# Lengths of q and k by transposes and squares in a gated delta-rule stage, with a reordered schedule

## The edit

For every pair and for q and k, PE now transposes the SiLU outputs (16 transposes of 128x128, in four groups of four, each into one bank of `d_pj`), ACT squares each group from the bank into SBUF (four instructions of 128x512 where there were two of 128x1024 from SBUF), which frees the bank, and DVE sums the squares by head (two reductions over 128x1024). The 16 selector products (8 each for q and k) are gone. Uses of `d_pj` go from one to four per pair for this; banks are freed by `squared` for them and by `pj_freed` for the others. In the orders: the first half of the values' projection goes ahead of the key products on PE, and its taps ahead of the weighing on DVE and of the copies on ACT; in even iterations the decay sums come ahead of k's projection on PE and the exponential first on ACT, and DVE does the taps of q and k in a row; squares of q come after the SiLU of k; in odd iterations the exponential stays behind the squares.

```diff
-        head_sel = m.sb("d_head_sel", [P, 2])
...
-        stat, rsq = m.sb("d_stat", [P, NT, 4]), m.sb("d_rsq", [P, NT, 2])
+        ssq, stat = m.sb("d_ssq", [P, 2, NT, 2]), m.sb("d_stat", [P, NT, 2])
...
-                uses.append(("len", p))
+                uses.extend([("sq", p, k) for k in range(4)])
...
-                    uses.append(("len", i + 2))
+                    uses.extend([("sq", i + 2, 0), ("sq", i + 2, 1)])
                 if even and quad >= 1:
                     uses.append(("out", quad - 1, 3))
+                if far:
+                    uses.extend([("sq", i + 2, 2), ("sq", i + 2, 3)])
             uses.extend([("out", QUADS - 1, k) for k in range(4)])
...
+        def freed(eng, count):
+
+            if count > 0:
+                last = order[count - 1]
+                mine = [u for u in order[:count] if (u[0] == "sq") == (last[0] == "sq")]
+                need(eng, "squared" if last[0] == "sq" else "pj_freed", len(mine))
+
+        def taps_done(kind, x):
+
+            return sum(1 for u in order[:use[kind, x, 1] + 1] if u[0] != "sq")
...
-            def lengths(p, t):
-
-                u = use["len", p]
-                need(pe, "squared", 2 * p + t + 1)
-                if t == 0:
-                    need(pe, "pj_freed", u - 1)
-                for n in range(NT):
-                    o = n * 4 + 2 * t
-                    last = nc.tensor.matmul(PJ[:, u % 2, o:o + 2], (sq, sk)[t][:, n * P:(n + 1) * P], head_sel[:], start=True, stop=True)
-                if t == 1:
-                    last.then_inc(s["lengths_done"], 1)
+            def turn_for_lengths(p, k):
+
+                u, (t, half) = use["sq", p, k], divmod(k, 2)
+                need(pe, "silu_done", convs["qk"[t], p] + 1)
+                freed(pe, u - 1)
+                for n in range(4):
+                    toks = slice((4 * half + n) * P, (4 * half + n + 1) * P)
+                    last = nc.tensor.transpose(PJ[:, u % 2, n * P:(n + 1) * P], kq[:, 1 - t, toks], ident[:])
+                last.then_inc(s["qk_turned"], 1)
 
...
-            lengths(0, 0)
-            lengths(0, 1)
+            for k in range(0, 2):
+                turn_for_lengths(0, k)
+            for k in range(2, 4):
+                turn_for_lengths(0, k)
...
                 results = even and quad >= 1
+                first, second = VCH * quad + (2 if even else 3), VCH * quad + 4
                 if inner:
+                    project("v", first, 0)
                     pairs(j, 0)
                 y_stage(i)
                 if inner:
                     pairs(j, 1)
-                first, second = VCH * quad + (2 if even else 3), VCH * quad + 4
-                if inner:
-                    project("v", first, 0)
                 z_stage(i)
                 if inner:
                     project("v", first, 1)
@@ -1620,21 +1628,24 @@
                 o_stage(i, 1)
                 if far:
                     project("q", j + 1, 1)
+                if even and far:
+                    decay_sums(j + 1)
                 if inner:
                     v_turn(j, 1)
                 if even:
                     if far:
                         project("k", j + 1, 0)
                         project("k", j + 1, 1)
-                        decay_sums(j + 1)
                     if results:
                         out_proj(quad - 1, 2)
                     if far:
-                        lengths(j + 1, 0)
+                        turn_for_lengths(j + 1, 0)
+                        turn_for_lengths(j + 1, 1)
                     if results:
                         out_proj(quad - 1, 3)
                     if far:
-                        lengths(j + 1, 1)
+                        turn_for_lengths(j + 1, 2)
+                        turn_for_lengths(j + 1, 3)
                 else:
                     if far:
                         gate_proj(quad + 1, 0)
@@ -1644,10 +1655,12 @@
                         gate_proj(quad + 1, 2)
                     o_turn(quad, 0)
                     if far:
-                        lengths(j + 1, 0)
                         gate_proj(quad + 1, 3)
-                        lengths(j + 1, 1)
+                        turn_for_lengths(j + 1, 0)
+                        turn_for_lengths(j + 1, 1)
                         decay_sums(j + 1)
+                        turn_for_lengths(j + 1, 2)
+                        turn_for_lengths(j + 1, 3)
...
             def squares(p, t):
-                need(act, "silu_done", convs["qk"[t], p] + 1)
                 need(act, ("w_done", "d_done")[t], 2 * p - 2)
-                nc.scalar.activation((sq, sk)[t], kq[:, 1 - t], ACT.Square).then_inc(s["squared"], 1)
+                for half in range(2):
+                    k = 2 * t + half
+                    need(act, "qk_turned", 4 * p + k + 1)
+                    nc.scalar.activation((sq, sk)[t][:, half * 512:(half + 1) * 512], PJ[:, use["sq", p, k] % 2, :], ACT.Square).then_inc(s["squared"], 1)
 
             def decays(p):
                 need(act, "decay_summed", p + 1)
@@ -1724,9 +1739,9 @@
                 nc.scalar.activation(decay.rearrange("p (a u) t -> p a (u t)", a=2), A[:], ACT.Exp).then_inc(s["decay_ready"], 1)
 
             def k_root(p):
-                need(act, "pj_freed", freed_by("len", p))
+                need(act, "stat_ready", p + 1)
                 need(act, "vn_ready", 2 * p)
-                nc.scalar.activation(root[:], stat[:, :, 2:4], ACT.Sqrt).then_inc(s["root_ready"], 1)
+                nc.scalar.activation(root[:], stat[:], ACT.Sqrt).then_inc(s["root_ready"], 1)
 
...
                 j, quad, even = i + 1, i // 2, i % 2 == 0
                 inner, far = j < GP, j + 1 < GP
                 first, second = VCH * quad + (2 if even else 3), VCH * quad + 4
+                if inner:
+                    tap("v", first, 0)
                 x32_even(i)
                 y_copy(i)
                 if not even:
                     o_root(i - 1)
                 if inner:
-                    tap("v", first, 0)
                     tap("v", first, 1)
                 u_copy(i, 0)
                 if not even and far:
@@ -1862,27 +1878,27 @@
                     o_root(i)
                 if even:
                     if far:
+                        decays(j + 1)
                         silu("q", j + 1)
                         tap("k", j + 1, 0)
-                        squares(j + 1, 0)
                         tap("k", j + 1, 1)
                         silu("k", j + 1)
+                        squares(j + 1, 0)
                         squares(j + 1, 1)
-                        decays(j + 1)
                 else:
                     if far:
                         gate_silu(quad + 1, 0)
                         silu("q", j + 1)
                         tap("k", j + 1, 0)
                         gate_silu(quad + 1, 1)
-                        squares(j + 1, 0)
                         tap("k", j + 1, 1)
                         gate_silu(quad + 1, 2)
                     ot_copy(quad, 0)
                     if far:
                         silu("k", j + 1)
+                        gate_silu(quad + 1, 3)
+                        squares(j + 1, 0)
                         squares(j + 1, 1)
-                        gate_silu(quad + 1, 3)
                         decays(j + 1)
                     ot_copy(quad, 1)
                     ot_copy(quad, 2)
@@ -1908,17 +1924,20 @@
                     else:
                         ins.then_inc(s["pj_freed"], 1)
 
-            def lengths(p):
-                u = use["len", p]
-                need(dve, "lengths_done", p + 1)
+            def lengths(p, t):
+                need(dve, "squared", 4 * p + 2 * t + 2)
+                nc.vector.tensor_reduce(ssq[:, t], (sq, sk)[t].rearrange("p (n h c) -> p n h c", h=2, c=T), AX_X, ALU.add).then_inc(s["summed"], 1)
+                need(dve, "summed", 2 * p + t + 1)
+                if t == 0:
+                    nc.vector.tensor_scalar(q_eps[:, p % 3], ssq[:, 0], 1e-6, DK * 1e-5, ALU.add, ALU.mult).then_inc(s["stat_chain"], 1)
+                    return
                 need(dve, "root_ready", p)
-                nc.vector.tensor_scalar(stat[:].rearrange("p n c -> p (n c)"), PJ[:, u % 2, 0:4 * NT], 1e-6, None, ALU.add).then_inc(s["pj_freed"], 1)
-                need(dve, "pj_freed", u + 1)
-                nc.vector.reciprocal(rsq[:], stat[:, :, 2:4]).then_inc(s["stat_chain"], 1)
-                need(dve, "stat_chain", 2 * p + 1)
+                nc.vector.tensor_scalar(stat[:], ssq[:, 1], 1e-6, None, ALU.add).then_inc(s["stat_ready"], 1)
+                need(dve, "stat_ready", p + 1)
                 need(dve, "decay_m_ready", p)
-                nc.vector.tensor_tensor(mult[:], rsq[:], beta_tok[:, :, 2 * p:2 * p + 2], ALU.mult).then_inc(s["mult_ready"], 1)
-                nc.vector.tensor_scalar(q_eps[:, p % 3], stat[:, :, 0:2], DK * 1e-5, None, ALU.mult).then_inc(s["stat_chain"], 1)
```

(73 more changed lines are left out.)

## The computation

```python
def short_conv(x, w):
    xp = jnp.pad(x, ((0, 0), (K - 1, 0), (0, 0)))
    return jax.nn.silu(sum(xp[:, k:k + x.shape[1], :] * w[:, k] for k in range(K)))   # K = 4 taps
def l2norm(x, eps=1e-06):
    return x * jax.lax.rsqrt(jnp.sum(x * x, axis=-1, keepdims=True) + eps)
...
q = short_conv(h @ Wq, conv_q_w).reshape(b, t, H, DK)     # DK = 48
k = short_conv(h @ Wk, conv_k_w).reshape(b, t, H, DK)
v = short_conv(h @ Wv, conv_v_w).reshape(b, t, H, DV)     # DV = 96
q, k = (l2norm(q), l2norm(k))
g = -jnp.exp(A_log) * jax.nn.softplus(h @ Wa + dt_bias)
beta = jax.nn.sigmoid(h @ Wb)
o = gated_delta_rule(q, k, v, g, beta)
# per step: S = S * exp(g); S = S + k (v - k S)^T * beta; o = (q * scale) S
gate = (h @ Wg).reshape(b, t, H, DV)
o = (rmsnorm(o, gnorm_w) * jax.nn.silu(gate)).reshape(b, t, VD) @ Wo
```

## Where the time went without the edit

| quantity | before |
|---|---|
| time, median of 3 (lowest to highest) | 1809.74 us (1804.64 to 1818.94) |
| the profiled execution: time, span | 1812.67 us, 1810.8 us |
| busy in the span: PE, DVE, ACT, POOL | 86%, 62%, 47%, 45% |
| mean granted PE clock of the span | 0.899 |

### Its profile

How to read it: one execution, slowest core, us unless ns; L and a number is a source line. 1 busy time by engine, 2 the same in 40 slices (tenths; PEclk the granted TensorE clock), 3 DMA queues, 4 the chain that set the end, 5 groups by cost and what they waited for, 6 DMA issues and landing times. The chain is left out here.

```text
span 1810.8 us, 41166 instructions
## 1 busy us (share of the span) xinstructions
PE 1562.3 (86%) x17619; PEld 1299.9 (72%) x17620; DVE 1124.3 (62%) x1681; ACT 858.2 (47%) x1072; POOL 820.3 (45%) x947
## 2 busy tenths in 40 slices
PE   7589999999999998488999999999999999975834
PEld 6457777777777776367887888788888878864712
DVE  6557777777777752644656656565665657434397
ACT  4324555455455541544565546555554655423135
POOL 0147768876877750544524343454424444301000
PEclk9869999999999998688898988999888899976956
DMA  5232122212222100111111110111111021101010
GB/s 215 55 56 46 37 49 52 46 37 55 46 46 43 37 2 1 55 27 40 36 28 37 39 33 16 40 36 38 31 34 37 13 51 19 46 7 48 17 45 24
DMA packets 202993, 73.36 MB, mean 41 GB/s; under 512 B 184188, under 2 KB 193468, under 8 KB 201532
## 3 DMA queue, kind: packets, MB, share of 16 engines
q1 hardware_dynamic: 202812, 70.74, 16.8%
HBM read 43.18 MB, written 8.39 MB: 28 GB/s over the span
## 5 line engine op out<-in xcount | busy, mean ns | idle before, releaser
L893 DVE TENSOR_REDUCE a_chunk_max<-a_ps_r 128x1 f32<-128x402 f32 x512 | 287.4, 575 | 124.3 <-PE a_ps_r L712 113.6
L850 ACT ACTIVATE a_probs<-a_ps_s 128x1024 f32<-128x1024 f32 (+1 forms) x208 | 213.2, 1025 | 260.1 <-PE a_ps_s L740 250.4
L1903 DVE SCALAR_TENSOR_TENSOR d_conv<-d_pj,d_tap_cols,d_conv 128x504 f32<-128x504 f32 x336 | 245.3, 733 | 64.7 <-ACT d_conv L1701 56.6
L657 POOL TENSOR_TENSOR a_probs_lo<-a_probs 128x1024 bf16<-128x1024 f32 x128 | 241.0, 1892 | 69.1 <-ACT a_probs L850 68.7
L712 PE MATMUL a_ps_r<-a_k_both,a_q_twice 128*128 128x402 f32 x512 | 205.0, 407 | 30.1 <-DVE a_chunk_max L893 18.8
L739 PE MATMUL a_ps_s<-a_q_twice,a_k_both 128*128 128x512 f32 (+1 forms) x416 | 176.8, 425 | 0.0
L740 PE MATMUL a_ps_s<-a_q_max,a_k_hi 72*128 72x512 f32 (+1 forms) x416 | 165.3, 397 | 0.0
L756 PE MATMUL a_ps_acc<-a_v_hi,a_probs 128*128 128x65 bf16 (+1 forms) x1664 | 152.4, 195 | 0.2
L757 PE MATMUL a_ps_acc<-a_v_lo,a_probs 128*128 128x64 bf16 (+1 forms) x1664 | 150.2, 194 | 0.0
L712 PEld LDWEIGHTS a_ps_r<-a_k_both,a_q_twice 128*128 128x128 f32 x512 | 100.1, 196 | 65.5 <-DVE a_chunk_max L893 31.9
L1701 ACT ACTIVATE d_conv<-d_pj,d_tap_cols 128x512 f32<-128x512 f32 x112 | 76.5, 683 | 116.7 <-PE d_pj L1384 116.5
(11 more groups left out here) (358 smaller groups left out, 3946.5 us busy)
## 6 DMA issues: line engine op xcount, KB each, us to landing
f_wts<-in_L_xattn_packed_dram SPq DMA_DIRECT2D x8, 1056.0 KB, 14.2
a_q_twice<-q_split SPq DMA_DIRECT2D x32, 256.0 KB, 5.9
a_k_hi<-a_k_both SPq DMA_DIRECT2D x16, 400.2 KB, 3.9
a_kv<-in_ctx_dram SPq DMA_DIRECT2D x16, 384.0 KB
a_q_max<-q_split SPq DMA_DIRECT2D x16, 256.0 KB, 3.4
d_raw_qk<-in_L_attn_qk_dram SPq DMA_DIRECT2D x16, 256.0 KB, 2.7
inv_back<-d_inv_both SPq DMA_DIRECT2D x16, 256.0 KB, 2.0
d_x_both<-inv_back SPq DMA_DIRECT2D x128, 32.0 KB, 2.4
```

The lines of the kernel that those rows point to most:

```text
L657: nc.gpsimd.tensor_tensor(probs_lo[0:w, g % LO_RING, :], probs[0:w, g % RING, :], upper[0:w, g % RING, :], ALU.subtract).then_inc(s["lo_po ...
L850: nc.scalar.activation(probs[0:width(k), g % RING, :], ps_s[g % 2][0:width(k), :], ACT.Exp).then_inc(s["exp_done"], 1)
L893: nc.vector.tensor_reduce(chunk_max[:, rows, c:c + 1], bank[:, 0:MC], AX_X, ALU.max).then_inc(freed[u % 2], 1)
L1903: ins = nc.vector.scalar_tensor_tensor(out=dst, in0=src[:, :, 0:T - d], scalar=taps[:, col, TAPS - 1 - d:TAPS - d], in1=dst, op0=ALU.mult, ...
```

## Timing with the edit

Faster: a run takes 1.3% less time than it did.

The changed kernel took 1791.71 us in the median (1790.78 to 1794.57) against 1807.54 us for the kernel before in the same runs: ratio 0.9873, 95% interval 0.9846 to 0.99. Faster by 1.3%, where 3.7% had been forecast. The profiled execution has a span of 1792.8 us against 1810.8, so 18.0 us are to be found.

What follows compares the result with a forecast made beforehand. TensorE was taken to bound the loop. Per pair, 1.7 us less work plus 4.5 us of clock, less 1.5 to 2.5 us of new waiting, gave net about 4.2 us, times 16 some 67 us: 1743 us, range 1703 to 1788.

Steps and rivals of the forecast that it cites:

- What bounds the loop: In the loop of about 770 us over 16 pairs, TensorE sets the pace: busy 94.5 us of 100.
- The two-column products bring the clock down: Once per pair, around the selector products, the clock falls; the low level, 1.2 GHz, then lasts some 10 us.
- What that is worth: Per pair, keeping the clock up where the selector products stood returns some 4.5 us on TensorE.
- Transposes keep the clock up: Transposes of 128 columns replacing the selector products keep TensorE's clock up, as bursts in the value turns do; some 4.5 us per pair.
- The order as a small extra: Earlier exponential, taps in a row and values' half ahead of the key products take back a little of the new waiting.
- New waits of 1.5 to 2.5 us per pair: TensorE waits 1.5 to 2.5 us more per pair for squares and additions on projection banks, near each even iteration's end.
- its way to the other side: Bank uses wait for squares behind k's SiLU; TensorE idles 5 to 6 us per pair, clock falls; near 1868 us; slower: 0.06.
- Less work on TensorE, 1.7 us per pair: Per pair, 32 selector instructions (3.8 us) go and 16 transposes (about 2.1 us) come: 1.7 us less TensorE work.

## Looking back

### Why the prediction was right in its direction and wrong in its size

The kernel went from 1807.5 to 1791.7 us; forecast were 1743 us and a range of 1703 to 1788. The main cause of the gain is that the odd iterations of the recurrent loop keep TensorE's clock at 2.4 GHz: seven of them fell from 388.3 to 342.8 us. The main cause that it is not larger is that the seven even ones grew from 339.6 to 360.6 us, by new waits and by falls of the clock, some with those waits and some behind the rows of transposes at the odd iterations' ends, which the change makes longer.

**What bounds the loop: right.** TensorE was said to set the pace. It was busy 646.8 of 680.4 us over 13 iterations before. Where nothing but the clock was mended (next paragraph) its busy time there fell by 46.9 us, and the kernel by 44.6.

**The two-column products bring the clock down: right, and shown.** The change takes out 32 matmul instructions per pair of heads that move two columns each, to sum squared lengths. With these 32 kept in the kernel before, but made to move 64 or 62 columns, in the same order and in about the same time each, the granted clock rose from 0.92 to 0.99 over 13 iterations and the kernel took 1770.6 us instead of 1815.2. In the odd iterations TensorE had been issuing products back to back (busy 55.8 of 56.8 us), so here a full row of instructions did not keep the clock. Nor do the narrow products bring it down every time: with the order of the change but these products kept, it stayed at 1.00 in two of seven odd iterations. The Trainium skill, in "TensorE: Matmul & The Clock Gate", section "What's actually happening", says that the gate goes by how busy the engine has lately been. In this case's trace the busy share does not tell the falls: TensorE stood at 98% in that odd iteration, whose granted clock was 0.85.

**What that is worth: wrong, the step that failed.** The prediction took 4.5 us per pair from one spell of low clock (10 us at an odd iteration's end) and gave all of it to the change. What the low clock cost before was not far from that; what failed is that the change gets back less than half. An estimate, from iterations that ran wholly at 1.00: before, they keep TensorE busy 48.5 us (odd) and 42.8 (even), by the kernel with the widened products; with the transposes 46.2 and 41.0. For iterations 1 to 13, seven of them odd, that is 596.5 us against a measured 646.8 before, and 569.4 against 596.5 in the changed kernel. So the low clock cost 50.3 us before, 3.9 per pair, and still costs 27.1, all of it in even iterations. The term was 1.8 us per pair and not 4.5.

**Transposes keep the clock up: wrong as a rule.** This was the condition of that term. With the transposes for the lengths put in and the old order kept, the kernel took 1836.9 us against 1814.3 before, and the clock was 0.91. At the odd iterations' ends 24 transposes, a wait of 1.4 us for the decay exponential and 32 small key products then followed one another, and the clock fell. The Trainium skill, in "TensorE: Matmul & The Clock Gate", section "PE-mode transpose", says that transposes do not count as activity of the engine in the way that products do. The case bears it out in part: the clock fell behind such rows of transposes in this kernel, and in the changed one behind three of the seven odd iterations' ends. It stayed at 1.00 behind the other four, and in the kernel with the widened products, where 16 transposes stand in a row.

**The order as a small extra: wrong.** The prediction said the moves "take back a little". One of them decides the gain: the first half of the values' projection, put ahead of the key products. With only that half put back behind them the kernel took 1811.1 us, ratio 0.9995 to before; with only that move added to the transposes it took 1797.3 us, where the transposes alone took 1836.9. The half is a dense projection of six products over 512 columns, put where TensorE otherwise waits for the exponential between rows of transposes and small products. So the direction came out right partly by luck: by what the prediction counted on, the transposes in place of the narrow products, the kernel gets slower. The early exponential (the decays of even iterations, moved forward), for its part, buys nothing: with it put back late, four even iterations fell to 47.0 us, but TensorE then waited 1.7 us for it at their ends, the clock fell in the odd ones (49.2 to 52 to 54 us), and the kernel took 1790.9 us. Nor does the order help by itself: its moves, with the selector products kept, took 1832.2 us.

**New waits of 1.5 to 2.5 us per pair: right in size, half wrong in place, and their price in clock left out.** TensorE is idle 23.8 us more over 13 iterations, 1.8 per pair. Part is the banks, as said (8.2 us, between 900 and 1500 us, for additions that free them). The largest single waits were not foreseen: the decay sums, moved forward, wait up to 4.8 us for GpSimd's rows of g, and the output projection waits 3.2 us for a bank that the taps of k free, which stand behind the exponential and two table loads on ScalarE. The clock falls with each of these waits, to 0.51 and 0.57 in the stretches around two of them. The prediction named such falls only in its way to the other side, and its sum has nothing for them.

**Less work on TensorE, 1.7 us per pair: about right.** By the same iterations at 1.00 it is 596.5 less 569.4, so 27.1 us or 2.1 per pair (an estimate). VectorE's reductions took 1.22 us each, as forecast, and no engine filled up.

So 2.1 of work and 1.8 of clock less 1.8 of waits is about 2.0 us per pair and not 4.2; at the loop's two ends another 8.5 us were lost.

What stays open: why the clock falls behind three of the seven odd iterations' ends and not behind the other four, which have the same rows of transposes; and what the change would give with both the clock and its order kept, as no kernel was run that has both.

### What to carry to other kernels

Before moving work about, look at the granted clock iteration by iteration and at what stands ahead of each fall: products that move only a few columns can cost as much again by the clock (3.6 us per pair here) as by their own time (3.8), and widening them may be free. Here it was also the better repair: 1770.6 us with the work kept, against 1791.7 with it replaced and the order changed. A gain in clock is not additive: work out each end of an iteration anew, put a dense projection where a wait, transposes and small products would meet, and count a moved step's inputs on every engine, as a step moved ahead of its producer stalls all that stands behind it. Two halves of a change that each cost 1% can gain 1% together, so try them in pairs and not only one at a time.

### What the runs showed of the hardware

Single-precision products against a 128x128 weight took the same time for 64 moved columns as for two (1.97 and 1.92 us for 16), so the columns did not set it; each weight load took 0.19 us in both. The granted clock fell with TensorE 95% busy, when the products were narrow (0.90 to 0.93 in six stretches of 100 us), and stayed at 1.00 through the same six when they were wide. And spells at the low level were traded between places: with the exponential late instead of early they left four even iterations and came back in the odd ones, for the same time of the kernel (1790.9 and 1791.7 us).
